# State-space stage: the residual addition one group later, the input in four pieces with eight tiles' statistics first

**Trace summary.** The page is one execution under the profiler, slowest core; times in us unless marked ns, Lnnn a source line. Parts: engine busy times, 40 slices in busy tenths (PEclk is TensorE's granted clock), DMA queues, the critical chain, the costliest instruction groups (busy, mean ns, idle before and its releaser), DMA issues. The chain is left out here.

```text
span 3611.2 us, 60146 instructions
## 1 busy us (share of the span) xinstructions
PE 2992.3 (83%) x21562; PEld 2132.2 (59%) x21563; DVE 2312.6 (64%) x5329; ACT 1662.5 (46%) x3106; POOL 1141.8 (32%) x772
## 2 busy tenths in 40 slices
PE   3888888888868999377479999999979979976997
PEld 2656566666645776144355555555556747866887
DVE  3999898989873443799746666666234425563444
ACT  1666666666633333255314555554324425532332
POOL 1777777777760000000000000000010002234665
PEclk8888888898977999688769999999678979957999
DMA  3121212121101000100011111111021220034554
GB/s 121 48 94 47 94 47 94 47 94 47 82 35 53 15 15 10 45 1 1 25 19 20 20 20 20 20 20 20 1 65 30 53 50 16 1 150 147 186 179 136
DMA packets 59668, 197.30 MB, mean 55 GB/s; under 512 B 12559, under 2 KB 36879, under 8 KB 49463
## 3 DMA queue, kind: packets, MB, share of 16 engines
q1 hardware_dynamic: 54167, 179.91, 16.0%
q0 software_dynamic: 5280, 14.44, 1.1%
HBM read 153.46 MB, written 15.36 MB: 47 GB/s over the span
## 5 line engine op out<-in xcount | busy, mean ns | idle before, releaser
L354 POOL TENSOR_TENSOR mamba_u<-mamba_dtx,mamba_bc 128x1024 f32<-128x1024 f32 x256 | 598.7, 2362 | 126.1 <-PE mamba_ps_y L606 126.0
L439 ACT ACTIVATE mamba_ps_decay<-mamba_dt,mamba_a 128x256 f32<-128x256 f32 x1024 | 427.0, 464 | 182.7 <-DVE mamba_hc L516 132.4
L507 DVE TENSOR_TENSOR_SCAN mamba_ps_decay<-mamba_ps_decay,mamba_u 128x1024 f32<-128x1024 f32 x192 | 439.2, 2288 | 0.0
L1735 ACT ACTIVATE self_prob<-self_ps_t 128x1024 f32<-128x1024 f32 x256 | 255.5, 1023 | 215.7 <-DVE self_ps_t L1839 171.8
L1957 PE MATMUL self_ps_s<-self_qk 16*128 16x256 f32 x1968 | 301.4, 426 | 54.4 <-DVE self_top L1828 47.8
L1983 PE MATMUL self_ps_t<-self_qk 20*128 20x256 f32 x2048 | 314.2, 431 | 1.9 <-ACT self_prob L1735 1.9
L1828 DVE CUSTOM_DVE_ANT_0 self_sums<-self_ps_s,self_bias 128x256 f32<-128x256 f32 x492 | 179.3, 421 | 171.1 <-PE self_ps_s L1957 142.9
L1673 POOL TENSOR_TENSOR self_ao<-self_part 128x512 f32<-128x512 f32 x16 | 20.4, 1276 | 809.5 <-DVE self_part L1856 809.5
L1957 PEld LDWEIGHTS self_ps_s<-self_qk 16*128 16x128 f32 x1968 | 180.1, 197 | 151.6 <-DVE self_top L1828 93.9
L1280 DVE TENSOR_REDUCE cross_top<-cross_ps_s 128x8 f32<-128x960 f32 x128 | 148.2, 1157 | 189.0 <-PE cross_ps_s L1398 189.0
L606 PE MATMUL mamba_ps_y<-ident,mamba_hc 128*128 128x128 f32 x1536 | 202.5, 283 | 78.4 <-DVE mamba_hc L516 78.4
(11 more groups left out here) (425 smaller groups left out, 6397.1 us busy)
## 6 DMA issues: line engine op xcount, KB each, us to landing
mamba_bc<-mamba_rows SPq DMA_DIRECT2D x32, 2048.0 KB, 9.2
experts_w<-in_moe_w_dram SPq DMA_DIRECT2D x39, 1024.0 KB, 5.4
self_qk<-self_stage SPq DMA_DIRECT2D x128, 96.0 KB, 3.7
cross_q<-cross_q SPq DMA_DIRECT2D x32, 224.0 KB, 2.9
experts_got<-rows SPq DMA_DIRECT2D x39, 128.5 KB, 2.4
X<-in_x_dram SPq DMA_DIRECT2D x1, 4096.0 KB, 14.1
cross_q<-cross_topT SPq DMA_DIRECT2D x256, 2.0 KB
scratch<-X SPq DMA_DIRECT2D x16, 256.0 KB, 6.8
```

Source lines behind the costliest of these rows:

```text
L354: nc.gpsimd.tensor_tensor(u[:, g % NU, :, :], dtx[k][:, m:m + 1, :].broadcast_to([P, Q, N]), bc[k][:, Q * q:Q * (q + 1), :], ALU.mult).the ...
L439: ins = nc.scalar.activation(decay_of(g)[:, s, :], dt[k][:, m, :], ACT.Exp, scale=a[:, m, Q * q + s:Q * q + s + 1])
L507: nc.vector.tensor_tensor_scan(flat(h_of(g)), flat(decay_of(g)[:, :, :]), flat(u[:, g % NU, :, :]), 0.0, ALU.mult, ALU.add).then_inc(h_rea ...
L1735: nc.scalar.activation(prob[n % RING][:, 2 - 2 * e:4 - 2 * e, :, :].rearrange("p j a n -> p j (a n)"), ps_t[1 - e][:, :, :], ACT.Exp).then ...
```

**Starting point.**

| | us |
|---|---|
| time, median of 3 runs | 3610.56 (3605.0 to 3619.22) |
| the profiled execution's own time | 3612.88 |
| its span | 3611.2 |
| first stage in it | 0 to about 1,075 |
| TensorE busy in the span | 2992.3 (83%) |
| VectorE busy | 2312.6 (64%) |
| ScalarE busy | 1662.5 (46%) |
| GpSimd busy | 1141.8 (32%) |

**Computes.**

```python
def _L0_attn_ref(hidden, ln_w, ln_b, in_w, in_b, conv_w, conv_b, xp_w, dtp_w, dtp_b, A_log, D, out_w, out_b):
    ...
    hn = (hidden - mu) / jnp.sqrt(var + 1e-05) * ln_w + ln_b
    proj = hn @ in_w.T + in_b
    x, gate = (proj[..., :inner], proj[..., inner:])
    xc = x.transpose(0, 2, 1)
    xc = lax.conv_general_dilated(...) + conv_b[None, :, None]
    x = jax.nn.silu(xc.transpose(0, 2, 1))
    params = x @ xp_w.T
    ...
    dt = jax.nn.softplus(dt_raw @ dtp_w.T + dtp_b)
    a = -jnp.exp(A_log)

    def step(state, ins):
        dt_t, x_t, b_t, c_t = ins
        decay = jnp.exp(dt_t[..., None] * a)
        state = decay * state + (dt_t * x_t)[..., None] * b_t[:, None, :]
        y_t = jnp.einsum('bdn,bn->bd', state, c_t) + D * x_t
        return (state, y_t)
    ...
    y = ys.transpose(1, 0, 2) * jax.nn.silu(gate)
    return hidden + y @ out_w.T + out_b

x = x + _L0_attn_ref(_layernorm(x, axis=-1), ...)
```

**Patch.** The input is loaded in four pieces by the stage itself. The statistics of tiles 0 to 7 come ahead of the weights' preparation, those of the other 24 tiles behind the release of the first batch. `out_w` has its own semaphore and is waited for only ahead of the output product. The addition to `X` is one group later, and the first two turns of a batch and their copies are one or two groups later.

```diff
-def setup(nc, A, X, ident, identb):
+def setup(nc, ident, identb):
...
-        @block.sync
-        def _(sp):
-            sp.dma_start(X[:, :, :], A["x"].rearrange("(n p) d -> p n d", p=P)).then_inc(x_loaded, 16)
-            sp.wait_ge(x_loaded, 16)
...
-    T_GATED, T_BACK, T_TAKE = (4, 8, 12, 16), (8, 10, 13, 17), (9, 11, 14, 18)
-    T_OUT, T_ADD = G + 6, G + 7
+    T_GATED, T_BACK, T_TAKE = (4, 8, 12, 16), (10, 11, 13, 17), (11, 12, 14, 18)
+    T_OUT, T_ADD = G + 6, G + 8
+    FIRST, XC = 8, 4
...
         @block.sync
         def _(sp):
+            def load_x(c):
+                sp.dma_start(X[:, c * NT // XC:(c + 1) * NT // XC, :],
+                             A["x"][c * NT // XC * P:(c + 1) * NT // XC * P, :].rearrange("(n p) d -> p n d", p=P)
+                             ).then_inc(x_loaded[c], 16)
+
+            load_x(0)
             for dst, name in loads:
                 sp.dma_start(whole(dst), A[f"mb_{name}"]).then_inc(loaded, 16)
+            for c in range(1, XC):
+                load_x(c)
+            sp.dma_start(whole(out_w), A["mb_out_w"]).then_inc(out_w_loaded, 16)
...
                 if g == F_COEF and not (type(i) is int and i == ITER - 1):
                     after(act, base_ready, i)
+                    act.wait_ge(coef_rest, 1)
...
-            layer_norm_stats(nc, ch, X, NT, stats, mv, pad)
-            inverse_root(nc, ch.link, mv, NT, veps, guess, tmp, r1)
...
+            def norm_of(lo, hi):
+
+                m, m2, v, g, w, ra, rb, co = (x[:, lo:hi] for x in (mv, mv2, veps, guess, tmp, r1, r2, coef))
+                n = hi - lo
+                layer_norm_stats(nc, ch, X[:, lo:hi, :], n, stats[:, lo:hi, :], m, pad)
+                inverse_root(nc, ch.link, m, n, v, g, w, ra)
...
+            dve.wait_ge(x_loaded[0], 16)
+            norm_of(0, FIRST)
+            nc.vector.tensor_copy(cf[0][:, :, :], coef[:, 0:TT, :]).then_inc(cf_ready, 1)
             dve.wait_ge(loaded, NLOAD)
...
             nc.vector.tensor_scalar(a[:, :, :], neg_a[:, :, :], -1.0, None, ALU.mult).then_inc(consts, 1)
-            nc.vector.memset(pad[:, :], 0.0).then_inc(cf_ready, 1)
+            for c in range(1, XC):
+                dve.wait_ge(x_loaded[c], 16)
+            norm_of(FIRST, NT)
+            nc.vector.memset(pad[:, :], 0.0).then_inc(coef_rest, 1)
...
                 if t == T_OUT:
                     pe.wait_ge(y_ready, (i + 1) * MC)
+                    pe.wait_ge(out_w_loaded, 16)
```

More of the change, by code:

```diff
@@ L137, in whole @@
     return t[tuple(slice(None) for _ in t.shape)]
-def setup(nc, A, X, ident, identb):
+def setup(nc, ident, identb):
     with Stage(nc, "setup") as st:
-        x_loaded, zeroed, made = st.sem("x_loaded"), st.sem("zeroed"), st.sem("made")
+        zeroed, made = st.sem("zeroed"), st.sem("made")
         block = st.block()
-        @block.sync
-        def _(sp):
-            sp.dma_start(X[:, :, :], A["x"].rearrange("(n p) d -> p n d", p=P)).then_inc(x_loaded, 16)
-            sp.wait_ge(x_loaded, 16)
         @block.gpsimd
@@ L259, in mamba @@
         rows = [nc.dram_tensor(f"mamba_rows{k}", (2 * NS, N), F32).ap() for k in range(2)]
-        loaded, consts, a_exp = sem("loaded"), sem("consts"), sem("a_exp")
+        x_loaded, loaded, out_w_loaded = [sem(f"x_loaded{c}") for c in range(XC)], sem("loaded"), sem("out_w_loaded")
+        consts, a_exp, coef_rest = sem("consts"), sem("a_exp"), sem("coef_rest")
         astep, pstep, ystep = sem("act_step"), sem("dve_step"), sem("y_step")
@@ L276, in mamba @@
         loads = [(in_w, "in_w"), (conv_w, "conv_w"), (brow, "brow"), (one0, "one0"), (a_log, "A_log"), (ln_w, "ln_w"),
-                 (ln_b, "ln_b"), (in_b, "in_b"), (xp, "xp"), (dtp_w, "dtp_w"), (Dw, "D"),
-                 (out_w, "out_w")]
+                 (ln_b, "ln_b"), (in_b, "in_b"), (xp, "xp"), (dtp_w, "dtp_w"), (Dw, "D")]
         NLOAD = 16 * len(loads)
@@ L458, in _ @@
             ch = Chain(dve, pstep)
-            layer_norm_stats(nc, ch, X, NT, stats, mv, pad)
-            inverse_root(nc, ch.link, mv, NT, veps, guess, tmp, r1)
[L461 to L470, removed]
+            def norm_of(lo, hi):
[3 more added lines that the diff above has]
+                inverse_root(nc, ch.link, m, n, v, g, w, ra)
+                ch.link(nc.vector.tensor_tensor(w, ra, ra, ALU.mult))
+                ch.link(nc.vector.tensor_tensor(m2[:, :, 1], m[:, :, 1], w, ALU.mult))
+                inverse_root(nc, ch.link, m2, n, v, g, w, rb)
+                ch.link(nc.vector.tensor_tensor(co[:, :, 0], ra, rb, ALU.mult))
+                ch.mark(nc.vector.scalar_tensor_tensor(out=co[:, :, 1], in0=m[:, :, 0], scalar=-1.0, in1=co[:, :, 0],
+                                                       op0=ALU.mult, op1=ALU.mult))
+                ch.mark(nc.vector.tensor_scalar(co[:, :, 2], ra, 1.0, None, ALU.add))
+                ch.link(nc.vector.scalar_tensor_tensor(out=co[:, :, 3], in0=m[:, :, 0], scalar=-1.0, in1=ra,
+                                                       op0=ALU.mult, op1=ALU.mult))
+            dve.wait_ge(x_loaded[0], 16)
+            norm_of(0, FIRST)
+            nc.vector.tensor_copy(cf[0][:, :, :], coef[:, 0:TT, :]).then_inc(cf_ready, 1)
             dve.wait_ge(loaded, NLOAD)
@@ L2860, in program @@
         Stage.used.clear()
-        setup(nc, A, X, ident, identb)
+        setup(nc, ident, identb)
         for kind in stages:
```

**Outcome.** Change in run time: +0.78%.

The kernel with the change takes 3638.36 us (median of 12 runs, 3620.68 to 3650.56); the kernel before takes 3609.93 us (12 runs, 3594.52 to 3627.77). The ratio is 1.0078, interval 1.0057 to 1.0099: slower by about 28 us, 0.8%.

A forecast was written before the change was run, and what follows sets the result against it. The change was to act in the first stage, where VectorE's preparation overlaps nothing at the start and VectorE paces the groups at each batch's turn: 3610.6 - 18.2 - 9 = 3583 us, range 3571 to 3595, chance 0.85 faster.

The forecast's parts named there:

- The start: Start of the first stage: first batch released near 22.4 us, 18.2 us earlier; the later statistics fit VectorE's idle time.
- The wait at the addition: Turn of each batch: VectorE's 3.60 us wait for the output product moves to the gating (L525) instead of vanishing.
- 0.5 us a batch, perhaps 0.8 since a copy leaves ScalarE's way: Turn of each batch: next scan starts 2.8 us after the output product, not 3.3; times 15, 7.5 to 12 us.
- The strongest way to slower: TensorE at half clock around the output product in a third of batches: 7 us in five batches; 3630 us, slower 0.02.

**Why the prediction was wrong.**

The prediction was 3583 us, 27 us faster; the kernel took 3638 us, 28 us slower. The main cause is a wait that the new order puts on TensorE in every batch: 4.56 us at the second turn for ScalarE's copy of the first, with TensorE at half clock behind it. A batch takes 64.85 us in place of 61.5. Positions below are us behind the start of the tanh after the convolution, which comes once a batch. The prediction had three parts.

**The start was right in its mechanism and nearly in its size.** The forecast was a release of the first batch at 22.4 us and a gain of 18.2 us, with the other 24 tiles' statistics hidden in VectorE's idle time. The batch was released at 22.9 us, VectorE still idled 6.27 us before its first work on it, and the first scan came 20.4 us earlier. Of these, 17.7 us are the release, and most of the rest is the second half of the first batch's gate products, which ran at full clock this time (1.31 and 1.98 us in place of 2.07 and 3.78). That rest is luck of the execution: with the old start and the new order the first scan came at 84.33 us in place of 88.84, with nothing changed ahead of it, and in four executions with the new start it came between 66.6 and 68.5 us. With the start alone the kernel took 3577.9 us, ratio 0.9942 (0.9915 to 0.9969).

**The wait at the addition moved as forecast.** The forecast was that the 3.60 us wait for the output product would turn into a wait of the gating for the sums behind it. It did: 2.91 us at the gating, none at the addition.

**The step that failed is "0.5 us a batch, perhaps 0.8 since a copy leaves ScalarE's way".** The sum followed VectorE's order alone; the copies and turns were taken as moved out of the way, with no check of where they went. The first two turns went from groups 8 and 10 to 10 and 11, and the second needs the copy of the first. Between the decays of group 11 and that copy ScalarE's order has a table load and the logarithm (group 10), another table load and the decays of group 12 (group 11). So TensorE idles 4.56 us at the second turn, where it waited 0.38 us before. This is the main cause, and it costs in two ways. The gate products start 2.3 us later (25.0 us behind the tanh in place of 22.7), and the clock, which before was at half from 21.4 to 28.3 us, is at half from 18.5 to 32.1 us in one batch and from 19.1 to 36.2 in the next. The gate products end 34.6 and 36.7 us behind the tanh in place of 31.6; beside the later start, they take 9.6 and 11.7 us in place of 8.9. The batches take 64.19 and 65.52 us in turn, 64.85 in the mean, in place of 61.5. From the first scan to the last addition 49 us are lost, against a start that gives 20.4.

The runs that show it: the new order alone, on the old start, took 3643.5 us, ratio 1.0111 (1.0062 to 1.016), with the same batches of 64.19 and 65.52 us. Moving only the first turn and its copy one group earlier, with the addition as late as in the change, cut the idle time to 1.55 us and the batch to 61.45 us; that kernel took 3586.2 us. And leaving the order as changed but letting TensorE work through idle transposes while it waits gave batches of 61.44 us and 3583.6 us, though the copy came just as late. So the loss needs the low clock that TensorE has for the gate products (mean 0.52 over them in the batch of 65.52 us, 1.00 with the idle transposes); with the copy as late but the clock full, the gate products started 23.9 us behind the tanh and ended at 30.1, and nothing was lost per batch. These transposes also take away the half clock that the kernel before has there (mean 0.69), so how much the late start alone would cost at the clock of before no run separates.

The Trainium skill, in "TensorE: Matmul & The Clock Gate" (Part 1, "What's actually happening"), has the clock gated between 1.2 and 2.4 GHz by how busy the engine has been. These traces agree: in the batches looked at the granted clock is 0.5 (1.2 GHz) or 1.00 (2.4 GHz), with other means only over stretches in which it changes, and over the gate products it is 0.5 for the most part with the wait left idle and 1.00 with work in it. The two table loads in front of the copy take 1.28 us each; the Trainium skill, in "ScalarE: Activation LUTs" ("What ACT_TABLE_LOAD costs"), has about 1283 ns for the load, and the trace agrees. That section adds a drain of about 1380 ns, and there the trace differs: the load starts 0.02 us after the decays end, and the logarithm 1.30 us after the load starts.

**The gain of 0.5 us a batch was there, but it was given back.** The forecast was that the next scan starts half a microsecond earlier once the addition stands a group later. With the addition late and one group between the first two turns, the sum of log and maximum (`dt`) starts 20.40 us behind the tanh against 20.92 with the old order: the forecast half microsecond, and not the 0.8. But the clock falls at 18 us rather than 21, the gate products end at 31.6 us in both, and the batch takes 61.45 against 61.47 us. Only with idle transposes at four waits, where the clock stays full through most batches, did these come down to 60.99 us; the three batches in which it fell for 3.4 us took 62.4 to 62.7.

**The strongest way to slower was near and misplaced.** It was the half clock around the output product in a third of the batches, with a time of 3630 us; slower had a chance of 0.02. Its sum does not come out either: 7 us in five batches on top of 3583 us make 3618, and the same again 3653. A longer half clock came, but around the second turn and the gate products, and in all batches: 13.6 and 17.1 us of it in place of 6.9. It was priced as bad luck; it came with a wait that the static order of two engines showed in advance.

**What to carry to other kernels.**

When a step is moved in a software pipeline, follow both ends of each handover that moves with it: a copy put into a later slot stands behind all that its engine has in that slot, and the in-order engine that needs it holds up unrelated work behind the wait. A wait of TensorE is to be priced twice, by its length and by the clock of the products behind it; filling the wait with idle products shows the second.

**What the runs showed of the hardware.**

The clock's half stretches stay in step with the batch. In the kernel before and with the start alone they lie from 21.4 to 28.3 and from 38.5 to 45.3 us behind the tanh, within 0.3 us, in the batches looked at, and with one group between the first two turns from 18.3 to 28.5 and from 38.8 to 45.6. Four different kernels (before, the start alone, one group between the first two turns, idle transposes at the second turn) settled within 0.1 us of 61.45 us a batch, though `dt` came up to 0.5 us and the end of the gate products up to 1.5 us earlier in some. The changed kernel did not settle to one length but to a pair, 64.19 and 65.52 us.

The kernel before loses clock in every batch looked at, with waits on TensorE no longer than 2.37 us ahead of it:

```profile
620.36 1.09 PE L606 MATMUL mamba_ps_y<-ident,mamba_hc 128*128 128x128 f32 x8 [1.22 <-DVE mamba_hc L516]
623.83 1.67 PE L606 MATMUL mamba_ps_y<-ident,mamba_hc 128*128 128x128 f32 x8 [2.37 <-DVE mamba_hc L516]
625.42 2.07 PE L585 MATMUL mamba_ps_f<-mamba_brow,mamba_one 32*128 32x512 f32 x2
```

Eight sums take 1.09 us before the second of these waits and 1.67 us behind it. 32 idle transposes a batch, run in 3.66 us inside a wait, cost nothing that shows while the clock is full.
